# Mixing the first 128 columns of T of the first half on four 32-row tiles instead of through a block-diagonal matrix

### Which function is being tuned?

```python
def reference(x, cond, table, w_gate, w_up, w_down):
    y = jnp.einsum('bct,bcd->bdt', x, table[cond])      # B=32, C=D=32, T=256
    h = silu(y @ w_gate) * (y @ w_up)                   # (32, 32, 1024)
    h_sparse = keep_the_two_largest_magnitudes_of_each_four(h)
    return x + h_sparse @ w_down
```

### What was edited?

The psum banks become one tensor of eight, with a fixed assignment to gates, ups and y. The first part (half 0, k = 0) is mixed by 16 products instead of four: each takes the 32 rows of one sample as a tile of its own, with that sample's `mix_w` as 32 columns, and writes to the bank of its sample's place in the group (banks 0 to 3). These products wait for the transposed table rows and not for the masked ones. The other parts are mixed as before. The reads of this y by ScalarE and VectorE go over the four banks, in runs of 32. One warm-up product less is run.

```diff
-    WARM_START = 13
+    WARM_START = 12
...
-        ring = [ctx.enter_context(nc.psum_tensor(f"bank{i}", [P, TH], f32)) for i in range(2 * RING)]
-        y_banks = ctx.enter_context(nc.psum_tensor("y_banks", [P, KT, TH], f32))
+        banks = ctx.enter_context(nc.psum_tensor("banks", [P, 8, TH], f32))
+
+        GATE_BANKS, UP_BANKS = [4, 5, 2], [0, 1, 3]
+        y_banks = banks[:, 6:6 + KT]
...
+        def mixed_y(half, k, end):
+            if (half, k) == (0, 0):
+                return banks[:, 0:NB, 0:GH * D].rearrange("p b (i d) -> p i b d", i=GH)
+            return y_banks[:, k:end].rearrange("p k (i b d) -> p (k i) b d", b=NB, d=D)
+
+        def split_y(part, half, k, end):
+            return y_hl[:, part, half, k:end].rearrange("p k (i b d) -> p (k i) b d", b=NB, d=D)
...
-                nc.scalar.activation(y_hl[:, HI, half, k:end], y_banks[:, k:end], ACT.Copy).then_inc(y_hi, 1)
+                nc.scalar.activation(split_y(HI, half, k, end), mixed_y(half, k, end), ACT.Copy).then_inc(y_hi, 1)
...
-                nc.vector.tensor_tensor(y_hl[:, LO, half, k:end], y_banks[:, k:end],
-                                        y_hl[:, HI, half, k:end].bitcast(f32), ALU.subtract).then_inc(y_lo, 1)
+                nc.vector.tensor_tensor(split_y(LO, half, k, end), mixed_y(half, k, end),
+                                        split_y(HI, half, k, end).bitcast(f32), ALU.subtract).then_inc(y_lo, 1)
...
-            def mixing(half):
+            def mixing_by_batch():
+
+                pe.wait_ge(x_in[0], 16)
+                pe.wait_ge(transposed, 1)
+                for g in range(GH):
+                    for b in range(NB):
+                        rows = slice(b * C, (b + 1) * C)
+                        last = nc.tensor.matmul(banks[:, b, g * D:(g + 1) * D], x_sb[rows, g, 0:P],
+                                                mix_w[rows, g, 0], start=True, stop=True)
+                last.then_inc(mixed, 1)
+
+            def mixing(half, first=0):
...
-                for k in range(KT):
+                for k in range(first, KT):
...
-                        if k == 0 and g == SPANS[span].start:
+                        if k == first and g == SPANS[span].start:
...
-            mixing(0)
+            mixing_by_batch()
+            mixing(0, 1)
             first_gates()
```

More of the change, by code:

```diff
@@ L126, in gate_bank @@
         def gate_bank(n):
-            return ring[2 * (n % RING)]
+            return banks[:, GATE_BANKS[n % RING]]
         def up_bank(n):
-            return ring[2 * (n % RING) + 1]
+            return banks[:, UP_BANKS[n % RING]]
+        def mixed_y(half, k, end):
[4 more added lines that the diff above has]
+            return y_hl[:, part, half, k:end].rearrange("p k (i b d) -> p (k i) b d", b=NB, d=D)
         def down_bank(half, k):
-            return y_banks[:, k] if half == 0 else (gate_bank(ACC_PAIR), up_bank(ACC_PAIR))[k][:]
+            return y_banks[:, k] if half == 0 else (gate_bank(ACC_PAIR), up_bank(ACC_PAIR))[k]
         Y_PIECES = [(0, k, k + 1) for k in range(KT)] + [(1, 0, KT)]
@@ L228, in gate_silu @@
                     act.wait_ge(h_done, n - 2)
-                nc.scalar.activation(silu[:, n % 3], gate_bank(n)[:], ACT.Silu).then_inc(silu_done, 1)
+                nc.scalar.activation(silu[:, n % 3], gate_bank(n), ACT.Silu).then_inc(silu_done, 1)
             def absolute(n):
@@ L366, in product @@
                     dve.wait_ge(h_lo_sent[0][j // 2], 16)
-                nc.vector.tensor_tensor(hs[u][:, j], up_bank(n)[:], silu[:, n % 3],
+                nc.vector.tensor_tensor(hs[u][:, j], up_bank(n), silu[:, n % 3],
                                         ALU.mult).then_inc(h_done, 1)
@@ L499, in warm_up @@
                 for _ in range(times):
-                    nc.tensor.matmul(ring[0][:], warm[:, 0:P], warm[:], start=True, stop=True)
-            def mixing(half):
+                    nc.tensor.matmul(gate_bank(0), warm[:, 0:P], warm[:], start=True, stop=True)
+            def mixing_by_batch():
[8 more added lines that the diff above has]
+            def mixing(half, first=0):
                 pe.wait_ge(x_in[half], 16)
@@ L537, in first_gates @@
                     for n in (0, 1):
-                        nc.tensor.matmul(gate_bank(n)[:], w_hl[0][:, s, 0, k, n], y_hl[:, m, 0, k],
+                        nc.tensor.matmul(gate_bank(n), w_hl[0][:, s, 0, k, n], y_hl[:, m, 0, k],
                                          start=i == 0, stop=i == len(terms) - 1)
@@ L548, in gate_up @@
                         continue
-                    last = split_product(dst[:], w, q, half, j)
+                    last = split_product(dst, w, q, half, j)
                 last.then_inc(pair_done, 1)
```

### What does the profiler show before the change?

The page is one execution under the profiler, slowest core; times in us unless marked ns, Lnnn a source line. Parts: engine busy times, 40 slices in busy tenths (PEclk is TensorE's granted clock), DMA queues, the critical chain, the costliest instruction groups (busy, mean ns, idle before and its releaser), DMA issues.

```text
span 79.6 us, 960 instructions
## 1 busy us (share of the span) xinstructions
PE 74.6 (94%) x333; PEld 59.3 (74%) x333; DVE 61.3 (77%) x89; ACT 41.6 (52%) x61; POOL 8.6 (11%) x18
## 2 busy tenths in 40 slices
PE   3998999999999999999999999999999999999920
PEld 1336888879888888888888888888888888888800
DVE  0017691699879999599999979999999999992330
ACT  6130853769353375599897679697370504700000
POOL 5550000000000013000804000006000000000000
PEclk9999999999999999999999999999999999999999
DMA  0848559983910004900199990004992000006303
GB/s 1 268 161 212 216 156 374 419 356 78 403 66 0 0 0 80 183 0 0 35 196 200 191 175 6 4 0 91 177 206 54 0 0 0 0 0 241 125 30 132
DMA packets 3076, 9.62 MB, mean 121 GB/s; under 512 B 480, under 2 KB 480, under 8 KB 2816
## 3 DMA queue, kind: packets, MB, share of 16 engines
q1 hardware_dynamic: 2144, 6.29, 21.9%
q0 software_dynamic: 928, 3.28, 21.6%
HBM read 5.38 MB, written 1.05 MB: 81 GB/s over the span
## 4 chain that ended last, share of the span: by engine, by line
PE 87%; DMA 5%; DVE 2%; issue 1%; DVEq 0%
PE bank L527 51%; PE bank L564 14%; PE y_banks L564 14%; PE y_banks L512 5%; PE bank L538 4%; DMA h<-in_table,rows_sb 3%; DMA cond_sb<-in_cond 2%; DVE gate_raw L417 1%; DVE h L342 1%; DVE h L333 1%; DVE rows_sb L421 0%; DVEq L416 0%; DVEq L340 0%
## 5 line engine op out<-in xcount | busy, mean ns | idle before, releaser
L527 PE MATMUL bank<-y_hl,up_hl 128*128 128x512 f32 x96 | 24.2, 389 | 0.0
L527 PE MATMUL bank<-y_hl,gate_hl 128*128 128x512 f32 x84 | 21.4, 390 | 0.0
L527 PEld LDWEIGHTS bank<-y_hl,up_hl 128*128 128x128 f32 x96 | 18.0, 188 | 3.8
L527 PEld LDWEIGHTS bank<-y_hl,gate_hl 128*128 128x128 f32 x84 | 15.7, 188 | 3.2
L229 ACT ACTIVATE silu<-bank 128x512 f32<-128x512 f32 x16 | 9.6, 597 | 12.5 <-PE bank L527 12.3
L367 DVE TENSOR_TENSOR h<-bank,silu 128x512 f32<-128x512 f32 x12 | 8.3, 688 | 4.6 <-ACT silu L229 4.5
L564 PE MATMUL y_banks<-h_hl,down_hl 128*128 128x512 f32 x48 | 11.0, 389 | 0.0
L564 PE MATMUL bank<-h_hl,down_hl 128*128 128x512 f32 x48 | 11.0, 389 | 0.0
L564 PEld LDWEIGHTS y_banks<-h_hl,down_hl 128*128 128x128 f32 x48 | 9.0, 188 | 1.9
L564 PEld LDWEIGHTS bank<-h_hl,down_hl 128*128 128x128 f32 x48 | 9.0, 188 | 1.9
L250 ACT ACTIVATE h_hl<-h 128x1024 fp32r<-128x1024 f32 (+1 forms) x8 | 6.7, 842 | 3.9 <-DVE h L403 3.9
(11 more groups left out here) (40 smaller groups left out, 67.8 us busy)
## 6 DMA issues: line engine op xcount, KB each, us to landing
h_hl<-h POOLq DMA_DIRECT2D x4, 512.0 KB, 6.1
x_sb<-in_x SPq DMA_DIRECT2D x2, 512.0 KB, 3.3
up_raw<-in_w_up SPq DMA_DIRECT2D x2, 512.0 KB, 5.0
down_raw<-in_w_down SPq DMA_DIRECT2D x1, 1024.0 KB, 8.1
gate_raw<-in_x_t SPq DMA_DIRECT2D x1, 1024.0 KB, 5.1
down_hl<-down_raw POOLq DMA_DIRECT2D x2, 512.0 KB, 4.8
out<-gate_raw SPq DMA_DIRECT2D x4, 256.0 KB, 2.3
gate_raw<-in_w_gate SPq DMA_DIRECT2D x2, 256.0 KB, 3.2
```

Source lines behind the costliest of these rows:

```text
L527: last = nc.tensor.matmul(dst, w_hl[w][:, s, q, k, j], y_hl[:, m, half, k], start=i == 0, stop=i == len(terms) - 1)
```

### What were the times without the change?

| what | value |
|---|---|
| time, median of 3 runs (lowest to highest) | 81.5 us (81.41 to 81.61) |
| time of the profiled execution | 81.4 us |
| its span | 79.6 us |
| PE busy, share of the span | 74.6 us, 94% |
| DVE busy, share of the span | 61.3 us, 77% |
| ACT busy, share of the span | 41.6 us, 52% |
| granted TensorE clock | 1.00 throughout |
| TensorE on the chain that ended last | one unbroken run, 6.71 us to 76.17 us |

### Did it help?

The edit hardly moved the run time (-0.34%).

The changed kernel takes 81.23 us (median of 15 runs, 80.98 to 81.57) against 81.50 us before (15 runs, 81.38 to 81.81). The ratio is 0.9966, 95% interval 0.9953 to 0.9979: faster by about 0.27 us. The profiled execution is one of the longer ones, 81.55 us with a span of 79.7 us, so its page shows an execution in which the change brought nothing (81.4 us and 79.6 us were the profiled ones of before), and that is what makes it worth reading.

The account below looks back on a forecast made before the run. The start of TensorE's useful work was taken to bound the end: mixing 0.6 us earlier, less a slower tiled first part (1.2 against 1.0 us), keeps 0.4 to 0.5 us; 81.5 - 0.45 = 81.05 us, range 80.6 to 81.8 us.

Parts of the forecast that it names:

- an earlier start that moves the end: Before the first mixing: TensorE never waits from 6.71 us on, so starting useful work 0.6 us earlier moves the end.
- the 0.45 us that were expected: Whole kernel: the net gain from the earlier mixing start, taking 81.5 us to 81.05 us.
- later work shifts along: After the gates' start, near 8.3 instead of 8.73 us: all later work moves earlier with it.
- the up weights would not bind: Up products behind the gates: low weights ready at 11.87 us, reached at about 12.3 us, so no wait.
- The start, expected 0.6 us earlier: First part's mixing: starts near 6.1 us without the masked product, twelve warm-up products at 5.12/13 us each being over.
- The first part, expected at 1.2 us: Tiled mixing, k = 0: 32 records take 1.2 us, weight load and product partly in turn; 1.0 us if fully side by side.
- the 0.2 us of the estimate: Tiled first part: estimated at 1.2 us against 1.0 us before, keeping 0.4 to 0.5 us of the 0.6 us.
- The gates, expected to follow without a wait: After mixing: y's high part comes 0.85 us after its part, against 1.0 us mixing k = 1; gates start near 8.3 us.
- The strongest way to the other side: Tiled first part: weight loads run one after the other, 32 records take 2.0 us, kernel about 81.9 us; slower given 0.23.

### Why was the prediction right, and where it was off?

**The main cause.** The kernel became faster because the mixing of the first part no longer waits for the masked block-diagonal matrix. With that wait alone put back, the tiles kept, the kernel took 81.46 us, ratio 0.9997 (0.9980 to 1.0014), against 0.9966 (0.9953 to 0.9979) for the change. That kernel kept the twelve warm-up products of the change as well, so neither they nor the tiles give the gain by themselves. Taking one warm-up product out of the kernel before gave 0.9989 (0.9973 to 1.0005), no gain clear of the noise.

**What held.** The forecast was 81.05 us, in a range of 80.6 to 81.8 us, by way of an earlier start that moves the end; 81.23 us was measured, 0.27 us of the 0.45 us that were expected. That later work shifts along held: from the end of the gates to the last product it took 64.55 us before (11.62 to 76.17 us) and 64.51 us in an execution with an early start (11.32 to 75.83 us, with 13 warm-up products). That the up weights would not bind held there too: the 24 products behind the gates took 5.44 us, as before. It does not hold in every execution: in the profiled one with 11 warm-up products, in which the gathered rows landed some 0.4 us late, the up weights were late as well, and those 24 products took 5.87 us.

**The start, expected 0.6 us earlier.** The prediction took 5.12/13 us for a warm-up product, from one execution, and had twelve of them over by the time of the transpose. That mean mixes two paces. The products go by at about 0.43 us, which for 512 columns is the clock's lower level of 1.2 GHz, and at about half of that once the clock has risen, and the moment of the rise differs from execution to execution: twelve took 4.12 us in one profile and 5.30 us in another. In the profile of the change they ended at 6.63 us, so that by the chain of waits the mixing started 0.08 us earlier and not 0.6 us; in one execution with thirteen the rise came early, they were over at 6.06 us, and the mixing began at 6.16 us, 0.55 us earlier. This is the step that failed: the mean of one execution, over two paces, was used as if it held in all. (The last 0.05 us are the hand-over: 0.15 us from the transposed table at 6.01 us to the first product, where the forecast had left 0.07 us.) How much of the median it costs was not settled by the runs made for it: 11, 12 and 13 warm-up products in the changed kernel gave 0.9944 (0.9926 to 0.9962), 0.9966 and 0.9973 in two comparisons, and 0.9982 (0.9959 to 1.0004), which falls in the expected direction, but with intervals that overlap.

The times on record, sorted by each execution's mean granted clock, say more, though no run was made to test it. A mean below 1.00 comes from a fall behind the last product (0.74 at 78 to 79.5 us in the profile of the change) and costs nothing itself, but in the profiles that read 0.991 to 0.994 twelve warm-up products took 5.29 or 5.30 us, slow to the end, and in those with thirteen that read 1.00 the thirteen took 5.12 and 4.74 us. Of the changed kernel's 15 executions the six at 0.992 to 0.994 have a median of 81.50 us and the eight at 1.00 one of 81.07 us; of 29 of the kernel before, the eleven at 0.991 to 0.996 have 81.60 us and the sixteen at 1.00 have 81.42 us. By this sorting the change gains about 0.35 us where the rise is early, near the forecast, and 0.1 us where it is late. In ten further executions of the changed kernel the two groups overlap (81.11 to 81.70 us below 1.00, 81.09 to 81.44 us at 1.00). That the median landed as near the forecast as it did therefore rests in part on how many executions had an early rise, which the forecast did not weigh.

**The first part, expected at 1.2 us against 1.0 us for the four products before.** Four tiles side by side take 0.11 us for a set of four records and 1.09 us for all 32 at the upper clock; in the profile of the change it was 1.24 us, because the first sets still ran at 0.22 us. The second part read 1.09 us in the chain where 1.01 us had been assumed. At the upper clock both together cost 0.16 us, near the 0.2 us of the estimate.

**The gates, expected to follow without a wait.** The prediction looked at the load of the up weights only. In the early execution, with 13 warm-up products, the load that came to bind was that of the second half of the first gate weights. ScalarE waited for it until 8.43 us, and the gates took 2.98 us against 2.89 us before, when ScalarE had come to it at 8.37 us without a wait. The sum in that execution is -0.55 + 0.16 + 0.09 = -0.30 us.

**The strongest way to the other side** was that the tiles' weight loads would run one after the other. They did not: with the same products ordered tile by tile the records of a single tile started 0.11 us apart and the 32 took 2.42 us; in turn over the four tiles a set of four records took that same 0.11 us and the 32 took 1.09 us. The Trainium skill (TensorE: Matmul & The Clock Gate, section "The mechanism") says in its list of what overlaps that a weight load overlaps products in flight only on other row groups. That loads and products of different row groups overlap agrees with these 0.11 us; the "only" does not agree with this case, where the measurement decides: 24 products on all 128 rows took 5.44 us, 227 ns each, though each has a load of 188 ns of its own and its 512 columns are 213 ns at 2.4 GHz. The same page (section "LDWEIGHTS (loading the stationary operand)") says that a 32 x 128 load takes as long as a 128 x 128 one; here the records of such loads lasted 187 ns and 192 ns (medians), which agrees.

### What carries over to other kernels?

An earlier start is only worth what the next thing in line leaves: list everything else that must be there by the new time, the engine's own warm-up and every load whose landing doesn't move, and not only the nearest one. Don't cost a warm-up by its mean in one execution: read the spacing of its records early and late and in more than one profile, and ask when it ends at the slow pace throughout. (That a shorter warm-up gains here is not shown: 11 products gave 0.9944, with an interval that overlaps that of 12.) Products on small row tiles should go to the tiles in turn; here that order alone made the first part 1.33 us shorter.

### What did the runs show of the hardware that was not expected?

- The clock's rise moved between executions of the same beginning: twelve warm-up products took from 4.12 to 5.30 us in five profiles. Up to 5.57 us the records of TensorE in the profiles of before and after are the same warm-up products at 0.43 us; before, the mixing then ran fast from 6.71 us, and after, records were still at the slow pace at 6.79 us. The granted clock of the page reads 1.00 in those first microseconds all the same (so does "1.00 throughout" in the table of before); the spacing shows the lower level.
- A stretch of narrow work was followed by a fall of the clock. Behind 2.42 us of 32-row products that ran one tile after the other, the granted clock read 0.59 at 9 to 10 us, 0.50 at 10 to 12 us and 0.70 at 12 to 13 us, though PE was busy throughout, and the twelve gate products took 3.93 us in place of 2.77 us. The profiles with the four tiles in turn show no such fall at that place. All four executions of the tile-by-tile order read a mean clock of 0.955 to 0.979. Why the clock fell was not tested.
